# A routed feed-forward with a shared expert: results by slot, gathered back by token

**Trace summary.** One profiled execution on the slowest core, in us unless ns is written; L12 is line 12 of the kernel. 1 busy time (PEld: TensorE's weight loads), 2 busy tenths in 40 slices (PEclk: granted clock), 3 DMA queues, 4 the chain that ended last, 5 costly groups with the idle time before them and its releaser, 6 DMA issues.

```text
span 423.9 us, 8038 instructions
## 1 busy us (share of the span) xinstructions
PE 391.5 (92%) x2589; PEld 355.5 (84%) x2589; DVE 278.2 (66%) x904; ACT 223.0 (53%) x611; POOL 288.4 (68%) x229
## 2 busy tenths in 40 slices
PE   4798656989999999999999999999999999999994
PEld 2455333758999999999999999999999999998784
DVE  4852999944666766776766676666677666665344
ACT  1667856543455555555555555555555555554231
POOL 0399798504478778777788788778778787764260
PEclk9988959899999999999999999999999999999999
DMA  7999680133465555555545565555456555544652
GB/s 212 336 366 328 214 298 1 33 117 83 152 128 84 79 87 91 113 79 89 85 83 82 83 117 90 78 88 90 78 80 124 81 88 81 83 69 51 179 194 99
DMA packets 41080, 51.87 MB, mean 122 GB/s; under 512 B 6816, under 2 KB 36256, under 8 KB 40960
## 3 DMA queue, kind: packets, MB, share of 16 engines
q0 software_dynamic: 16704, 23.35, 35.1%
q1 hardware_dynamic: 22464, 25.38, 18.5%
q10 hardware_dynamic: 1872, 2.62, 1.7%
HBM read 33.04 MB, written 20.13 MB: 125 GB/s over the span
## 4 chain that ended last, share of the span: by engine, by line
PE 80%; DVE 6%; ACT 4%; POOL 3%; DMA 2%; SPq 2%; issue 2%; ACTq 0%; DVEq 0%; POOLq 0%
PE gu_x L1012 34%; PE h_y L1038 12%; PE gu_x L1038 9%; PE h_y L844 8%; PE gu_x L844 4%; PE gu_x L977 4%; PE h_y L906 3%; PE gu_x L893 2%; PE h_y L916 2%; DMA w2r_raw<-w2rT 2%; PE h_y L1051 2%; POOL w_lo L464 1%; POOL w2r L464 1%; POOL w2m_lo L464 1%; ACT w_hi L526 1%
## 5 line engine op out<-in xcount | busy, mean ns | idle before, releaser
L490 POOL DMA_INDIRECT sum<-y_sb,s_all x87 | 138.8, 1595 | 33.8 <-issue 25.4
L477 POOL DMA_INDIRECT x_gathered<-hid_rows,g_all x87 | 86.1, 989 | 54.3 <-DVE x_lo L787 19.6
L612 ACT ACTIVATE silu<-gu_x 128x176 f32<-128x176 f32 x151 | 48.1, 318 | 90.1 <-PE gu_x L1012 90.1
L793 DVE SCALAR_TENSOR_TENSOR h<-silu,w_slot,gu_x 128x176 f32<-128x176 f32 x87 | 34.6, 397 | 53.7 <-ACT silu L612 52.6
L799 DVE TENSOR_TENSOR a_lo<-h_y,a_hi 128x256 fp32r<-128x256 f32 x151 | 63.0, 417 | 0.6 <-ACT a_hi L615 0.6
L1012 PE MATMUL gu_x<-w_hi,x_hi 128*128 x174 | 58.7, 337 | 0.6 <-issue 0.5
L615 ACT ACTIVATE a_hi<-h_y 128x256 fp32r<-128x256 f32 x151 | 58.2, 385 | 0.9 <-PE h_y L844 0.9
L844 PE MATMUL h_y<-ident_sb,h 128*128 128x128 f32 x302 | 57.6, 272 | 0.3 <-DVE h L795 0.2
L1012 PE MATMUL gu_x<-w_lo,x_hi 128*128 x174 | 56.3, 323 | 0.0
L1012 PE MATMUL gu_x<-w_hi,x_lo 128*128 x174 | 56.1, 322 | 0.0
L1012 PE MATMUL gu_x<-w_hi,xd_hi 128*128 128x352 f32 x128 | 46.7, 364 | 0.0
(11 more groups left out here) (173 smaller groups left out, 967.9 us busy)
## 6 DMA issues: line engine op xcount, KB each, us to landing
w_lo_raw<-w13T SPq DMA_DIRECT2D x8, 704.0 KB, 5.7
w_hi_raw<-sum SPq DMA_DIRECT2D x6, 512.0 KB, 6.8
w2m_lo_raw<-w2mT SPq DMA_DIRECT2D x8, 256.0 KB, 6.2
w2r_raw<-w2rT SPq DMA_DIRECT2D x8, 256.0 KB, 6.9
sum<-arena SPq DMA_DIRECT2D x4, 512.0 KB, 4.8
hid_rows<-arena ACTq DMA_DIRECT2D x3, 512.0 KB, 7.7
sum<-x_rows SPq DMA_DIRECT2D x3, 512.0 KB, 5.8
x_gathered<-hid_rows,g_all POOLq DMA_INDIRECT x87, 2.9
```

The lines of the kernel that those rows point to most:

```text
L477: nc.gpsimd.indirect_dma_start(out=xg[:, s % RING, :], out_offset=None, in_=hid_dram, in_offset=bass.IndirectOffsetOnAxis(ap=g_all[:, s:s ...
L490: nc.gpsimd.indirect_dma_start(out=sums[t % 2], out_offset=bass.IndirectOffsetOnAxis(ap=s_all[:, t:t + 1], axis=0), in_=y_sb[:, t % RING, ...
L612: nc.scalar.activation(sil[:, b], ps_gu[b][:, 0:I], ACT.Silu).then_inc(s_sil, 1)
L793: nc.vector.scalar_tensor_tensor(hid_e[:, b, 0:I], sil[:, b], w, ps_gu[b][:, I:I2], ALU.mult, ALU.mult)
```

**Old kernel.**

| what | value |
|---|---|
| time, median of 3 (lowest to highest) | 425.9 us (425.18 to 427.62) |
| the profiled execution: time; span | 425.68 us; 423.9 us |
| busy: PE, DVE, ACT, POOL | 391.5, 278.2, 223.0, 288.4 us |
| DVE, means in the loop: h 397 and 258 ns, a_lo 417, x_lo 419, w_pick 225 | |
| one-hots begin on DVE; routing indices ready | 69.23 us; 97.62 us |

**Computes.**

```python
q_emb = relu(cond @ W3 + b3)                         # 64 x 256
h = relu(((32 * x + x.sum(1, keepdims=True)) * q_emb[:, None]) @ W2 + b2)   # 2048 tokens x 256
scores = softmax(h @ gate_w.T)                       # 16 experts
topk_w, topk_ids = top_k(scores, 6); topk_w /= topk_w.sum(-1) + 1e-20
combine = einsum('tk,tke->te', topk_w, one_hot(topk_ids, 16))
for e in range(16):                                  # I = 176
    g, u = split(h @ w13[e].T, 2); out += combine[:, e:e+1] * ((silu(g) * u) @ w2[e].T)
g, u = split(h @ sw13.T, 2)                          # shared expert, IS = 352
out = x + out + (silu(g) * u) @ sw2.T                # float32
```

**Patch.** Three tiles are dense instead of four, so 93 units are routed and 48 dense. Group 0 alone has its shared expert in the front; groups 1 to 3 become 18 units of 256 tokens and 128 hidden columns in the loop. The loop's order is twelve dense units, all routed units, then dense and shared units mixed. Each routed result is stored in slot order by a plain DMA. After the last of these stores, 78 indirect DMAs gather the results by token, six for each of 13 tiles, into a ring of twelve, and VectorE adds them between its work on the last units. Routing is done in two halves of the tokens; VectorE computes the weight residues of two of the eight pairs of experts, and GpSimd those of three pairs after the first gathers.

```diff
-    TD = TG
+    TD = 3
...
+    PASSES = [range(0, min(2, TD))] + ([range(2, TD)] if TD > 2 else [])
+    DENSE = [(t, e) for p in PASSES for e in range(E) for t in p]
+    SHARED = [(g, q, j) for g in range(1, NG) for q in range(2) for j in range(SJ)]
+    HEAD = 12
+    LAST = len(DENSE) - HEAD + len(SHARED)
+    S_AT = {(0, 20, 40)[g - 1] + 2 * (q * SJ + j): n for n, (g, q, j) in enumerate(SHARED)}
+    units = [("d", n) for n in range(HEAD)] + [("r", n) for n in range(NT)]
+    d_next = HEAD
+    for n in range(LAST):
+        if n in S_AT:
+            units.append(("s", S_AT[n]))
+        else:
+            units.append(("d", d_next))
+            d_next += 1
+    NU = len(units)
+    assert NU == NT + len(DENSE) + len(SHARED)
...
+    CG = 12
+    GATHERED = TR * top_k
+    s_add_at = {last_of("s", lambda n: n // SJ == h) + 2: h for h in range(2 * (NG - 1))}
+    adds_at, ADDS = {}, []
+    nxt = 0
+    for i in range(U_LAST, NU + 2):
+        mine = [("s", s_add_at[i])] if i in s_add_at else []
+        until = min(GATHERED, (i - U_LAST - 8) * 29 // 20) if i < NU + 1 else GATHERED
+        while nxt < until:
+            mine.append(("g", nxt))
+            nxt += 1
+        adds_at[i] = mine
+        ADDS += mine
+    assert nxt == GATHERED and len(ADDS) == GATHERED + len(s_add_at)
...
+        BY_POOL, BY_DVE, POOL_FIRST = (0, 1, 2, 5, 6, 7), (3, 4), 3
...
+            for n in range(NT):
+                sp.wait_ge(s_yout, n + 1)
+                sp.dma_start(y_dram[n * P:(n + 1) * P, :], y_sb[:, n % RING]).then_inc(s_yst[n % RING], 16)
...
+            for t in range(TR):
+                sp.wait_ge(s_acc, tile_added(t))
+                sp.dma_start(out[(TD + t) * P:(TD + t + 1) * P, :], total(t)).then_inc(s_out, 16)
...
+            pieces(range(POOL_FIRST))
...
+            for s in range(RING):
+                gather(s)
+            pieces(range(POOL_FIRST, len(BY_POOL)))
+            pool.wait_ge(s_wlo, 4 * len(BY_POOL))
+            for s in range(RING, NT):
+                gather(s)
+                if s in lo_at:
+                    hi, lo, src = chunk(lo_at[s])
+                    pool.wait_ge(s_chi, lo_at[s] + 1)
+                    nc.gpsimd.tensor_sub(lo, src, hi.bitcast(F32)).then_inc(s_clo, 1)
...
-                t = s - LAG
-                if t == 0:
-                    pool.wait_ge(s_sum0, SUMS)
-                    pool.wait_ge(s_basest, 16 * EARLY)
-                    pool.wait_ge(s_sidx, 1)
-                if t >= 0:
-                    pool.wait_ge(s_yout, t + 1)
-                    if t >= 2:
-                        pool.wait_ge(s_scat[(t - 2) % RING], 16 * ((t - 2) // RING + 1))
-                    nc.gpsimd.indirect_dma_start(
-                        out=sums[t % 2], out_offset=bass.IndirectOffsetOnAxis(ap=s_all[:, t:t + 1], axis=0),
-                        in_=y_sb[:, t % RING, :], in_offset=None, compute_op=ALU.add,
-                        oob_is_err=True).then_inc(s_scat[t % RING], 16)
...
+            for n in range(GATHERED):
+                if n >= CG:
+                    pool.wait_ge(s_acc, added("g", n - CG))
+                nc.gpsimd.indirect_dma_start(
+                    out=piece[n % CG], out_offset=None, in_=y_dram,
+                    in_offset=bass.IndirectOffsetOnAxis(ap=slot_of[:, n:n + 1], axis=0),
+                    oob_is_err=True).then_inc(s_piece[n % CG], 16)
...
-            for g in range(1, NG):
-                pool.wait_ge(s_suma[g], 32)
-                nc.gpsimd.tensor_tensor(sum_a[g], sum_a[g], sum_b[g], ALU.add).then_inc(s_add, 1)
...
+            route(0, xd_low)
+            route(1, lambda: token_weights(0))
+            token_weights(1)
...
+            accs = [0]
+            def accumulate(kind, n):
+                if kind == "s":
+                    a, b = res_half[n], ps_sd
+                    dve.wait_ge(s_sdps, n + 1)
+                    dve.wait_ge(s_xh, 16 * 2 * (NG - 1))
+                else:
+                    a, b = total(n // top_k), piece[n % CG]
+                    dve.wait_ge(s_piece[n % CG], 16 * (n // CG + 1))
+                if accs[0]:
+                    dve.wait_ge(s_acc, accs[0])
+                nc.vector.tensor_tensor(a, a, b, ALU.add).then_inc(s_acc, 1)
+                accs[0] += 1
...
+                if s is not None:
+                    g, q, j = SHARED[s]
+                    pe.wait_ge(s_clo, FIRST_CHUNKS)
+                    if g > 1:
+                        pe.wait_ge(s_clov, (g - 1) * NXC)
+                    h_of = slice(q * HALF, (q + 1) * HALF)
+                    w_of = slice(j * P, (j + 1) * P)
+                    for v in range(2):
+                        m = 0
+                        for k in range(KC):
+                            for w, h in ((sw_hi, gx_hi3), (sw_lo, gx_hi3), (sw_hi, gx_lo3)):
+                                last = nc.tensor.matmul(ps_gu[b][:, v * HALF:(v + 1) * HALF], w[0][:, k, v, w_of],
+                                                        h[:, k, h_of], start=(m == 0), stop=(m == 3 * KC - 1))
+                                m += 1
...
+                    for u in range(2):
+                        of_u = slice(u * P, (u + 1) * P)
+                        for m, (a, w) in enumerate(((hi, sw_hi), (hi, sw_lo), (lo, sw_hi))):
+                            last = nc.tensor.matmul(ps_sd[:, u * H:(u + 1) * H], a[:, of_u], w[1][:, j],
+                                                    start=(j == 0 and u == 0 and m == 0), stop=(j == SJ - 1 and m == 2),
+                                                    skip_group_check=True)
...
+            for i in range(-2, NU + 2):
+                b = i % 2
                 if 0 <= i < NU:
-                    n, j = sparse(i), dense(i)
-                    if j is None:
-                        if n % RING == 0:
-                            for at_n, e in enumerate(experts(n)):
-                                tile_expert[n + at_n] = e
-                        pe.wait_ge(s_xlo, n + 1)
-                        e = bass.ds(tile_expert[n], 1)
-                        hi, lo = x_hi[:, n % 2], x_lo[:, n % 2]
-                    else:
-                        t, e = j // E, slice(j % E, j % E + 1)
-                        hi, lo = xd_hi[:, :, t * P:(t + 1) * P], xd_lo[:, :, t * P:(t + 1) * P]
-                        if j == 0:
-                            pe.wait_ge(s_xdlo, 1)
-                    if i == 0:
-                        pe.wait_ge(s_wlo, len(PIECES))
-                    m = 0
-                    for k in range(KC):
-                        for a, w in ((hi, w13_hi), (hi, w13_lo), (lo, w13_hi)):
-                            ak = a[:, k * P:(k + 1) * P] if j is None else a[:, k]
-                            last = nc.tensor.matmul(ps_gu[b][:, 0:I2], ak, w[:, e, k],
-                                                    start=(m == 0), stop=(m == 3 * KC - 1))
-                            m += 1
-                    last.then_inc(s_gu, 1)
-                if 0 <= i - 1 < NU:
+                    gate_up(i, b)
...
+                n = unit("r", i + 2)
+                if n is not None:
+                    x_transposes(n)
...
+                    down(i - 2, b)
```

More of the change, by code:

```diff
@@ L18 @@
 RING = 4
-LAG = 6
 def reuse(eng, sem, value):
@@ L58, in adaln_moe_ffn @@
     NT = TK + E - 1
-    EARLY = NG // 2
+    NR = TR * P
     W = H + 2 * top_k
[L61 to L66, removed]
+    HALF = 2 * P
+    assert NT <= P and IR <= 48 and TD <= TG and NG == 4 and TG == 4 and SJ == 3
@@ new lines, in adaln_moe_ffn, with unit, transposed, last_of @@
+    NU = len(units)
+    assert NU == NT + len(DENSE) + len(SHARED)
+    U_LAST = HEAD + NT
+    def unit(kind, i):
+        return units[i][1] if 0 <= i < NU and units[i][0] == kind else None
+    def transposed(i):
+        return len([k for k, _ in units[:i + 1] if k != "s"])
+    def last_of(kind, test):
+        return max(i for i, (k, n) in enumerate(units) if k == kind and test(n))
+    def first_of(kind, test):
+        return min(i for i, (k, n) in enumerate(units) if k == kind and test(n))
@@ new lines, in adaln_moe_ffn @@
+    SPLIT = 256
+    SW13, SW2 = KC * 2 * SJ * P, SJ * H
+    SWN = SW13 + SW2
+    assert SWN % SPLIT == 0 and KC * GT % SPLIT == 0
+    NWC, NXC = SWN // SPLIT, KC * GT // SPLIT
+    FIRST_CHUNKS = NWC + NXC
+    hi_at = {HEAD + 8 + 5 * c: c for c in range(FIRST_CHUNKS)}
+    lo_at = {16 + 5 * c: c for c in range(FIRST_CHUNKS)}
+    assert max(lo_at) < NT
+    both_at = {}
+    for g in range(2, NG):
+        step = last_of("s", lambda n: SHARED[n][0] == g - 1) + 4
+        for c in range(NXC):
+            both_at[step + c] = FIRST_CHUNKS + (g - 2) * NXC + c
+        assert step + NXC + 1 < first_of("s", lambda n: SHARED[n][0] == g)
@@ L136, in adaln_moe_ffn @@
[L136 to L152, removed]
+        GX = KC * GT
+        AT_SEL = GX
+        AT_H0 = R_END
+        AT_H1 = AT_H0 + GX
+        AT_ROWS = AT_H1 + GX
```

(235 more changed lines are left out.)

840 lines of the change are left out of this document (369 added, 471 removed).

**Outcome.** The kernel now needs 3.7% less time.

The kernel after takes 411.4 us (409.23 to 413.94, four runs) against 426.8 us (425.18 to 430.09): a ratio of 0.9633, 95% interval 0.9545 to 0.972. The profiled execution took 413.94 us with a span of 412.1 us, so it is the slowest of the four.

A forecast was written before the change was run, and what follows sets the result against it. TensorE was taken to bound the kernel from the loop's begin, a routing chain before it. 80 (front) + 4 (waits) + 310 (units) + 3 (adds) + 9 (end) = 406 us span, plus 1.8: 408 us, range 396 to 422.

The forecast's parts named there:

- The place of the loop: Front: the loop begins near 80 us instead of 100.9, about 15 us from group 1's three shared units, 5 us from the rest.
- The share given to the halves: Front: softmax and top-k of the tokens' first half move under the second's loading; with the later residues, 5 us saved.
- The residues put off: Front: only half of the weight residues are wanted before the loop; together with the routing in halves, 5 us saved.
- The loop: Loop of units: 93 at 2.00 us, 48 at 1.78 and 18 at 2.13 sum to 310 us, against 289 plus 31 before.
- The wait ahead of the routed units: Loop's start: twelve dense units cover the gathers and other residues, which also land on VectorE; 4 us allowed for waits.
- VectorE's adds: Loop, beside dense units: VectorE's adds of 0.42 us each barely fit a dense unit; 3 us allowed.
- The end: After the loop: twelve adds and the last stores end the kernel, 9 us.
- The scatter-adds: Loop: the scatter-adds leave GpSimd's loop and 78 gathers come behind it; no separate gain was given for their leaving.
- The way to slower: Front stays at 100.9 us and VectorE paces 93 routed units at 2.2 us; time about 447 us; slower given 0.07.

**Why the prediction was right, and which of its steps were not.**

The main cause of the 15.4 us, by stages, is the front. In the profiled executions the loop of units begins 19.8 us sooner (80.75 us against 100.57), the work from its first matmul to TensorE's last takes about as long as before (322.0 against 319.2 us) and the end grows by 5.2 us; these make 11.8 us, as the profiled execution of the kernel after was the slowest of its four. The largest part of the front's gain is the three float32 shared units of group 1, which left it: the kernel before without them alone took 416.3 us against 428.0 and began its loop at 89.35 us, and the kernel after with three such units put in began its loop at 100.09 us.

By these prices, leaving the front would not have paid by itself. As six split units of 2.13 us in the loop, group 1 takes 12.8 us there, more than the 11.7 us that its leaving gave the kernel before. The loop could take them because one tile fewer is dense: 16 dense units at 1.78 us (28.5 us) became six routed ones at 2.00 us (12.0 us). This is arithmetic from measured prices; neither the tile's change alone nor the move of the units alone was run, so how the gain is shared between them is argued and not shown.

- **The place of the loop.** The prediction had it begin near 80 us, of which 15 us were to come from group 1's three units and 5 us from routing the tokens in halves and from computing half of the residues later. The place was right (80.75 us), and the units are the larger part; but that it came out within 1 us is partly luck. The units moved the loop by 11.2 us where routing was as before, and by 19.3 us where it was new. The share given to the halves failed: with softmax and top-k of all tokens in one batch the kernel took 411.6 us and began its loop at 78.12 us. The residues put off hold: with all of GpSimd's residues ahead of the gathers, the one-hots took 1,598 and 1,217 ns instead of 558 and 443, and the stretch from the first of them to the loop 33.6 us instead of 29.6. The rest is read from rows and was not run. The steps from the mask of chosen experts to the first one-hot took 18.0 us before, with GpSimd busy for 16.3 of them, and 7.6 us after, with GpSimd busy for 1.3 (one cast of the slots: 1.68 us and 0.20); of the 10.4 us between these, some 4 are the dense weights, now computed behind the one-hots, and one shared product fewer. Why the mask itself is ready at 43.5 us instead of 51.2 stays open; the halves are not the reason.
- **The loop.** The sum was 93 routed units at 2.00 us, 48 dense ones at 1.78 and 18 shared ones at 2.13, 310 us. The units kept these prices: 1.98 us, and 3.92 us for a dense and a shared one together. Against before, the 16 dense units saved pay for six routed units and for group 1's six shared units, with 3.7 us over. Groups 2 and 3 take 25.6 us as twelve units, where 30.7 us passed before from the last gate and up of a dense unit to TensorE's last matmul. With the 4 and 3 us allowed for waits and adds, 317 us were forecast from the loop's first matmul to TensorE's last, and 322.0 were measured; the next step shows where that was lost.
- **The wait ahead of the routed units.** 4 us were allowed. TensorE idled 5.7 us there, and ran the next 4.0 us at a granted clock of 0.50, which is 1.2 of its two levels of 1.2 and 2.4 GHz; so did the loop's first 4.3 us. At the higher level these 8.3 us would have been about 4 us (a 352-column matmul began every 0.29 us at the lower level and every 0.16 at the higher). This term was mis-sized: some 10 us instead of 4. With all residues ahead of the gathers, TensorE did not idle there, and the whole stretch took 312.6 us instead of 322.0. The page "TensorE: Matmul & The Clock Gate" of the Trainium skill, in its part 1 on the clock gate, says that the throttled clock is the default state and that activity releases it; the trace agrees, with 0.50 from 109.8 to 113.8 us, behind 5.7 us of idle time, and 0.99 from there on.
- **VectorE's adds.** 3 us were allowed for them beside the last units. Without the 78 gathers and their adds the loop took 321.4 us instead of 322.0: they cost 0.6 us. That they fit was right: the gathers were issued some 1.3 us apart, and TensorE was busy for 106.35 of the last 107.3 us.
- **The end.** 9 us forecast, 9.4 us measured. Without gathers and adds it is 2.6 us.
- **The scatter-adds.** The prediction gave their leaving no price, and they had hardly any: the kernel before without them took 425.6 us against 428.8, at most about 1% less. By these two runs the exchange of scatter-adds for gathers is by itself a small loss: the scatter-adds were hidden under TensorE's units, and the gathers and their adds cost 7.5 us of time (403.9 us without them), nearly all behind the last unit. Whether the new order of the loop could be had with the scatter-adds was not run.
- **The way to slower.** It needed a front that stays at 100.9 us and a routed stretch at 2.2 us per unit. The front did not stay, and 93 routed units from 109.81 to 295.42 us make 2.00 us each.

The time was 3 us over the forecast of 408 us, inside its range. The wait and the low clock took some 6 us more than allowed, and the adds 2.4 us less: part of the error cancelled.

**What to carry to other kernels.**

In a kernel that one engine bounds from a certain moment on, work in front of that moment costs its length as far as it sits on the chain, and what it costs depends on what else is there: the three float32 units were worth 11 us of the loop's begin with the old routing and 19 us with the new. Set that against their price behind that moment, about 12.8 us as six split units: by these prices, moving them pays only together with the shorter routing, or where the loop has given up other work. Before replacing a DMA scheme, ask whether the units above it leave room: the hidden scatter-adds here were worth at most about 1%, and gathers that begin only when all results are stored left 6.8 us of adds and stores exposed at the end. When side work (here the weight residues) is put off to clear a chain, look at who needs it next; here 4 to 5 us gained in the front came back as 5.7 us of idle time and a restart at half of the clock.

**What the runs showed of the hardware.**

VectorE's one-hot products with two inputs in SBUF took 2.7 to 2.9 times as long while GpSimd subtracted (1,598 against 558 ns, 1,217 against 443 ns). The page "SBUF — State Buffer" of the Trainium skill, section "Who interferes with whom", says that a VectorE instruction with two SBUF inputs contends with a GpSimd instruction that reads SBUF; its summary of rules for kernel authors adds that the second of the two to issue blocks until the first finishes. The trace agrees: a stretched step lost 0.8 to 1.0 us, less than one of GpSimd's subtractions, which took 1.3 to 1.7 us each.

Two profiles of the same front (the kernel after, and the one without gathers) began the loop at 80.75 and 78.44 us, and two of the front of before at 100.57 and 104.77 us. A difference of 2 to 4 us in one profile of this front is not yet an effect. Counting from a step inside the front narrows that: from the first one-hot to the loop, the two profiles of the kernel after's front took 29.6 and 28.5 us.
